# Fourth layer's turned queries copied from a place that a register holds, and a first norm that waits for the tokens alone, in a four-layer transformer on eight cores

## The chip, the cores and the metric

One Trainium2 chip, eight cores, one launch of the same program on each. Four cores share a batch row: each of them works out the row's first three layers in full, and the fourth layer for its own 256 of the 1024 tokens. The metric is the device time in microseconds of the slowest core.

## The reference

Four layers, each an attention and a feed-forward part, on x of 2 x 1024 x 128 float32. The change acts in two places: the normalization ahead of the first layer, and the position scores of the fourth layer's attention (16 heads of 8).

```python
def _layernorm(x, axis=-1, eps=1e-05):
    m = jnp.mean(x, axis=axis, keepdims=True)
    v = jnp.var(x, axis=axis, keepdims=True)
    return (x - m) / jnp.sqrt(v + eps)

# fourth layer's attention
def _relative_shift(pos_score):
    B, Hh, S1, S2 = pos_score.shape
    padded = jnp.concatenate([jnp.zeros((B, Hh, S1, 1), pos_score.dtype), pos_score], axis=-1)
    padded = padded.reshape(B, Hh, S2 + 1, S1)
    return padded[:, :, 1:].reshape(B, Hh, S1, S2)
p = (pe @ Wp).reshape(S, H, dh)
content = jnp.einsum('bihd,bjhd->bhij', q + u_bias, k)
pos = jnp.einsum('bihd,jhd->bhij', q + v_bias, p)
pos = _relative_shift(pos)
attn = jax.nn.softmax((content + pos) * scale, axis=-1)
```

The shift takes, for a query i, the scores of query i for the keys up to i, and those of query i + 1 for the keys behind i + 1.

## The kernel before

The program is a row of stages, each a block in which the five engines run their own instruction lists and meet at semaphores. In the first stage SyncE loads the tokens and the first layer's weights, waits for all of them, and the next stage then takes the norm. In the fourth layer's attention a head has two steps of 128 queries each; GpSimd turns the head's position queries by sines and cosines into two versions of 257 columns (`rot[..][0]`, `rot[..][1]`), and TensorE multiplies them with a table of sines and cosines. For the three shares of 256 keys that other cores own, a core uses the one or the other version throughout, shifted by a column for the second: which one depends on the core, and since all cores run one program, the choice is made by factors 0 and 1 that are loaded as data (`before`). ScalarE writes version 0 times its factor into `chosen`, VectorE adds version 1 times its factor, and TensorE waits for `chosen_made` at the first step of a head. VectorE does this for the next head at the second step of each head, ahead of that step's mask, row maximum and the transpose of the previous step's exponentials.

Of the kernel before, what the change touches and what calls it, by code (L numbers as in the profile page):

```python
# [5 lines left out]
ALU = mybir.AluOpType  # L6
ACT = mybir.ActivationFunctionType
AX = mybir.AxisListType
F32 = mybir.dt.float32
# [70 lines left out]
    c.sems.clear()  # L80


def load_phase(c, x_dram, loads):


    nc = c.nc
    with ExitStack() as ctx:
        loaded = c.sem(ctx, "inputs_loaded")
        zeroed = c.sem(ctx, "ident_zeroed")
        made = c.sem(ctx, "ident_made")  # L90
        block = ctx.enter_context(nc.Block())

        @block.sync
        def _(sp):
            sp.dma_start(c.x[:, :, :], x_dram.rearrange("b (u p) d -> p (b u) d", p=P)).then_inc(loaded, 16)
            for dst, src in loads:
                sp.dma_start(dst, src).then_inc(loaded, 16)
            sp.wait_ge(loaded, 16 * (1 + len(loads)))

        @block.gpsimd  # L100
        def _(pool):
            nc.gpsimd.memset(c.ident[:, :], 0.0).then_inc(zeroed, 1)
            pool.wait_ge(zeroed, 1)
            nc.gpsimd.affine_select(out=c.ident[:, :], in_=c.ident[:, :], compare_op=ALU.not_equal, fill=1.0,
                                    base=0, pattern=[[-1, P]], channel_multiplier=1).then_inc(made, 1)
            pool.wait_ge(made, 1)


def norm_phase(c, tag, src, out, outT, gain=None, shift=None):


    nc = c.nc
    with ExitStack() as ctx:
        stats = c.sb(ctx, f"{tag}_stats", [P, NT, 6], F32)
        mv = c.sb(ctx, f"{tag}_mv", [P, NT, 2], F32)
        rstd = c.sb(ctx, f"{tag}_rstd", [P, NT], F32)
        stat = c.sem(ctx, f"{tag}_stat")
        aggr = c.sem(ctx, f"{tag}_aggr")
        var_eps = c.sem(ctx, f"{tag}_var_eps")
        root = c.sem(ctx, f"{tag}_root")  # L120
        normed = c.sem(ctx, f"{tag}_normed")
        turned = c.sem(ctx, f"{tag}_turned")
        kept = c.sem(ctx, f"{tag}_kept")
        block = ctx.enter_context(nc.Block())

        @block.vector
        def _(dve):
            for t in range(NT):
                nc.vector.bn_stats(stats[:, t, :], src[:, t, :]).then_inc(stat, 1)
            dve.wait_ge(stat, NT)  # L130
            for t in range(NT):
                nc.vector.bn_aggr(mv[:, t, :], stats[:, t, :]).then_inc(aggr, 1)
            dve.wait_ge(aggr, NT)
            nc.vector.tensor_scalar(rstd[:, :], mv[:, :, 1], EPS, None, ALU.add).then_inc(var_eps, 1)
            dve.wait_ge(root, 1)
            nc.vector.reciprocal(rstd[:, :], rstd[:, :]).then_inc(var_eps, 1)
            dve.wait_ge(var_eps, 2)
            for t in range(NT):
                nc.vector.tensor_scalar(out[:, t, :], src[:, t, :], mv[:, t, 0:1], rstd[:, t:t + 1],
                                        ALU.subtract, ALU.mult).then_inc(normed, 1)  # L140

        @block.tensor
        def _(pe):
            for g in range(NC):
                pe.wait_ge(normed, 4 * (g + 1))
                for j in range(4):
                    t = 4 * g + j
                    last = nc.tensor.transpose(c.psum[:, g, j * P:(j + 1) * P], out[:, t, :], c.ident[:, :])
                last.then_inc(turned, 1)

        @block.scalar
        def _(act):
            act.wait_ge(var_eps, 1)
            nc.scalar.activation(rstd[:, :], rstd[:, :], ACT.Sqrt).then_inc(root, 1)
            for g in range(NC):
                act.wait_ge(turned, g + 1)
                dst = outT[:, g * CH:(g + 1) * CH]
                if gain is None:
                    nc.scalar.activation(dst, c.psum[:, g, :], ACT.Copy).then_inc(kept, 1)
                else:  # L160
                    nc.scalar.activation(dst, c.psum[:, g, :], ACT.Identity, scale=gain, bias=shift).then_inc(kept, 1)
            act.wait_ge(kept, NC)
# [79 lines left out]
def attention_pos_phase(c, tag, q_dram, k_dram, v_dram, heads_out, pos):  # L242
# [19 lines left out]
    with ExitStack() as ctx:  # L262
# [10 lines left out]
        sums_at = [c.sb(ctx, f"{tag}_sums_at{j}", [P, FOLD, BLOCK], F32) for j in range(2)]  # L273
        out_parts = [c.sb(ctx, f"{tag}_out_parts{j}", [P, ROWS], F32) for j in range(2)]
        recip = [c.sb(ctx, f"{tag}_recip{j}", [ROWS, QS], F32) for j in range(2)]
        rot = [[c.sb(ctx, f"{tag}_rot{r}_{j}", [P, UC], F32) for r in range(2)] for j in range(NR)]
        chosen = [c.sb(ctx, f"{tag}_chosen{j}", [P, OTHERS, NQ], F32) for j in range(NR)]
        unit_rows = [c.sb(ctx, f"{tag}_unit_rows{j}", [P, 2, UC], F32) for j in range(2)]
        spun = [c.sb(ctx, f"{tag}_spun{r}", [P, 2, UC], F32) for r in range(2)]
# [5 lines left out]
        unit_kept = c.sem(ctx, f"{tag}_unit_kept")  # L285
        unit_spun = c.sem(ctx, f"{tag}_unit_spun")
        unit_added = c.sem(ctx, f"{tag}_unit_added")
        before_taken = c.sem(ctx, f"{tag}_before_taken")
        chosen_made = c.sem(ctx, f"{tag}_chosen_made")
        scores_ready = c.sem(ctx, f"{tag}_scores_ready")  # L290
        side_ready = c.sem(ctx, f"{tag}_side_ready")
# [108 lines left out]
        def _(pe):  # L400
            def scores(n, head, u):
# [17 lines left out]
                for half in range(2):  # L419
# [3 lines left out]
                    if half == 0:  # L423
# [1 line left out]
                        if edge < NQ:  # L425
                            nc.tensor.matmul(out[:, edge:NQ], rotated[1][:, later], pos["table"][:, edge:NQ], start=False, stop=False)
                        if u == 0:
                            pe.wait_ge(chosen_made, head + 1)
                    for share in range(max(lo // NQ, 1), hi // NQ):
                        keys = slice(share * NQ, (share + 1) * NQ)  # L430
                        last = nc.tensor.matmul(out[:, share * NQ - lo:(share + 1) * NQ - lo], chosen[head % NR][:, share - 1, rows],  # L431
# [55 lines left out]

        @block.vector
        def _(dve):
            def choose(head):  # L490

                later = slice(1, NQ + 1)
                dve.wait_ge(unit_added, 2 * (head + 1))
                for x in range(OTHERS):
                    dve.wait_ge(before_taken, OTHERS * head + x + 1)
                    part = chosen[head % NR][:, x, :]
                    made = nc.vector.scalar_tensor_tensor(part, rot[head % NR][1][:, later], pos["before"][:, OTHERS + x:OTHERS + x + 1],  # L497
                                                          part, ALU.mult, ALU.add)
                made.then_inc(chosen_made, 1)

            def side(n, u):

                dve.wait_ge(side_ready, n + 1)
# [32 lines left out]
                                        ALU.mult).then_inc(head_done, 1)  # L536

            def step(n, head, u):
                if u == QT - 1 and head + 1 < HB:
                    choose(head + 1)  # L540
                top(n, u)
                if n + 1 < TILES:
                    side(n + 1, (n + 1) % QT)
                if n > 0:
                    turn(n - 1)

            choose(0)
            side(0, 0)
            every_step(step)
            turn(TILES - 1)  # L550
# [3 lines left out]

        @block.scalar
        def _(act):
            def take_before(head):
                act.wait_ge(unit_added, 2 * head + 1)
                after(act, scores_ready, QT * (head - NR + 1))
                for x in range(OTHERS):  # L560
                    nc.scalar.activation(chosen[head % NR][:, x, :], rot[head % NR][0][:, 0:NQ], ACT.Copy, scale=pos["before"][:, x:x + 1])\  # L561
                        .then_inc(before_taken, 1)

            def exps(n, head, u):
                act.wait_ge(max_ready, n + 1)
# [19 lines left out]

            def step(n, head, u):
                if u == 0 and head + 1 < HB:
                    take_before(head + 1)
                exps(n, head, u)
                if head + AHEAD < HB:  # L590
                    keep_unit(head + AHEAD, u)
# [2 lines left out]
            for head in range(2):  # L594
                for r in range(2):
                    keep_unit(head, r)
            take_before(0)
            for r in range(2):
                keep_unit(2, r)
            every_step(step)  # L600
# [905 lines left out]
        c.nc.tensor.matmul(bank[:, 0:P], c.ident[:, :], c.ident[:, :], start=True, stop=True)  # L1506


def layer0(c, w, loads, held, scratch_fills):


    nc = c.nc
# [5 lines left out]
    scale = c.sb(held, "l0_scale", [P, 2], F32)  # L1518
    weights = c.sem(held, "l0_ffn_weights")
    late = LateLoads(c, held, loads, scratch_fills)  # L1520
    norm_phase(c, "l0_norm", c.x, c.xn, c.xnT)
    with ExitStack() as ctx:
        vh = c.sb(ctx, "l0_vh", [P, 1, HB * UT * DH], F32)
        q_dram = nc.dram_tensor("l0_q_dram", [HB, NPART, DH, S], BF16).ap()
# [1 line left out]
        with ExitStack() as prep:  # L1526
# [6 lines left out]

            @block.tensor
            def _(pe):
                for m in range(3 * NC):
                    side, g = divmod(m, NC)
                    after(pe, kept, m - 7)
# [24 lines left out]
            def _(dve):  # L1563
                for n in range(len(split.halves)):
                    split.part_steps(dve, n)
                nc.vector.tensor_tensor(w0[:, :], w["l0_k0"][:, 0, :].bitcast(U8), w["l0_k0"][:, 1, :].bitcast(U8), ALU.subtract).then_inc(weights, 1)
                nc.vector.tensor_scalar(scale[:, 0:1], w["l0_s"][:, 0:1], 4.0, None, ALU.mult).then_inc(weights, 1)
                nc.vector.tensor_scalar(scale[:, 1:2], w["l0_s"][:, 1:2], 2.0, None, ALU.mult).then_inc(weights, 1)
# [538 lines left out]
def layer3(c, w, wT, a):  # L2107
# [5 lines left out]
    with ExitStack() as ctx:  # L2113
# [9 lines left out]
        with ExitStack() as prep:  # L2123
# [74 lines left out]
            def _(sp):  # L2198
# [5 lines left out]
                split.store_steps(sp, drams)  # L2204
                sp.wait_ge(stored, split.store_count() + 16 * (B * NPART + 1))
        pos = {"q_dram": drams[2], "w_dram": w_dram, "table": w["pos_table"], "spin": spin, "fold": w["fold"],
               "masks": w["pos_masks"], "before": w["before"], "v_stored": v_stored}
        attention_pos_phase(c, "l3_att", drams[0], drams[1], v_dram, heads_out, pos)
        project_own_phase(c, "l3_out", heads_out, w["l3_o"][:, :], w["l3_bo"])
    experts(c, w, wT)  # L2210
# [206 lines left out]
def core_constants(share):  # L2417
# [17 lines left out]
    for u in range(QT):  # L2435
# [6 lines left out]
        "pos_spin": spin.astype(np.float32),  # L2442
        "pos_masks": masks,
        "own": np.tile((np.arange(SHARES) == share).astype(np.float32), (P, 1)),
        "before": np.tile(np.array(others + [not x for x in others], np.float32), (P, 1)),
    }


def build(nc, a, out, layers=4):
    with ExitStack() as ctx:  # L2450
# [88 lines left out]
        load("pos_table", [P, S], F32, a["pos_table"])  # L2539
        load("pos_masks", [P, QT, 2, P + 1], I32, a["pos_masks"])  # L2540
        load("own", [P, SHARES], F32, a["own"])
        load("before", [P, 2 * (SHARES - 1)], F32, a["before"])
        load("lower", [P, E * E], F32, a["lower"])
        load("quarters", [P, 3 * DH], F32, a["quarters"])
        load("fold", [P, BLOCK + P // BLOCK], F32, a["fold"])
# [1 line left out]
        with ExitStack() as raw:  # L2547
# [8 lines left out]
            bias_scratch, band_scratch = [[nc.dram_tensor(f"l1_{s}_scratch{j}", [UT, P * PITCH], F32).ap() for j in range(2)]  # L2556
                                          for s in ("bias", "band")]
            scratch_fills = [(x, 0.0) for x in bias_scratch] + [(x, NOWHERE) for x in band_scratch]
            load_phase(c, a["L0_attn_input_sequence"], loads[:first])
            with ExitStack() as held:  # L2560
                layer0(c, w, loads[first:], held, scratch_fills)
            weights_phase(c, w, wT, turned_weights)
        if layers > 1:
            layer1(c, w, wT, bias_scratch, band_scratch)
# [50 lines left out]
```

## Time and profile before

| what | value |
|---|---|
| time, median of 3 runs | 1052.99 us (1038.73, 1052.99, 1088.91) |
| profiled execution: its own time, its span | 1041.71 us, 1039.6 us |
| spans of the eight cores | 1026.6 to 1039.6 us |
| busy over the whole span: TensorE, VectorE, ScalarE, GpSimd | 855.5, 672.4, 576.4, 160.2 us |
| tokens' load (512 KB), from issue at 0.74 us to landing | 4.9 us |
| last of the first layer's small loads, to landing | 5.5 us |
| `chosen` by ScalarE, x48: first to last start | 850.5 to 983.2 us |
| matmuls on `chosen`, x192: first to last start | 854.3 to 992.3 us |
| one addition by VectorE into `chosen`: shortest, median, longest | 443, 857, 2109 ns |

The profile is of one execution, on the slowest core (core 5). The span runs from the first to the last instruction. Busy time of an engine counts its compute instructions. The idle time that a row names is the wait just ahead of its instructions. The fourth layer's attention lies between about 850 and 995 us, and the norm of the first layer in the first 19 us.

### The profile page before, as it was taken

What the parts mean: (1) busy time and instruction counts of PE and PEld (TensorE: products, weight loads), DVE (VectorE), ACT (ScalarE), POOL (GpSimd) and SP (SyncE); (2) the same over time, 40 slices, a digit from 0 to 9 for tenths busy, and PEclk for the clock granted to TensorE, in tenths of its full rate; (3) what the DMA queues carried; (4) which work ended last, traced back from release to release, by engine and by line L of the source; (5) the groups of instructions that cost most, each with busy time, mean ns of one, the idle gap of its engine ahead of it and who ended that gap; (6) DMA issues with size and microseconds to landing.
All of it is one profiled execution on the core that took longest, in us unless ns stands there. A gap on an engine that the chain in (4) does not pass through costs nothing. (4 is left out here: it accounts for less than half of the span.)

```text
span 1039.6 us, 18952 instructions; the slowest of 8 cores (1026.6 to 1039.6 us)
## 1 busy us (share of the span) xinstructions
PE 855.5 (82%) x7097; PEld 488.5 (47%) x7097; DVE 672.4 (65%) x1149; ACT 576.4 (55%) x1131; POOL 160.2 (15%) x342
## 2 busy tenths in 40 slices
PE   3499999999896268999999999996489338888858
PEld 2033333333453034666666666654357226666645
DVE  2778888882004365677778788823444639999954
ACT  2067777778324235777888888772233324444422
POOL 0100000000000300000101001000000046677510
PEclk9589999999996555899999999996789669999979
DMA  2214345520000476697788786510000031111100
GB/s 58 84 56 123 114 137 158 149 81 13 1 0 2 160 221 190 188 267 227 215 264 267 236 278 208 188 63 1 0 1 1 28 111 49 46 44 44 36 2 6
DMA packets 117371, 112.09 MB, mean 108 GB/s; under 512 B 20880, under 2 KB 104896, under 8 KB 117280
## 3 DMA queue, kind: packets, MB, share of 16 engines
q1 hardware_dynamic: 115216, 110.36, 35.3%
q8 instruction: 57, 0.93, 0.4%
q10 hardware_dynamic: 2064, 0.52, 0.2%
q14 instruction: 34, 0.28, 0.1%
HBM read 64.72 MB, written 45.91 MB: 106 GB/s over the span
## 5 line engine op out<-in xcount | busy, mean ns | idle before, releaser
L1345 DVE TENSOR_REDUCE l_att_negmax<-psum 128x1 f32<-128x1024 f32 x128 | 155.8, 1224 | 43.9 <-PE psum L1266 43.9
L1392 ACT ACTIVATE l_att_probsT<-psum 128x512 f32<-128x512 f32 x256 | 148.9, 597 | 45.9 <-PE psum L1285 44.1
L992 DVE TENSOR_REDUCE l_att_negmax<-psum 128x1 f32<-128x1024 f32 x128 | 156.7, 1225 | 4.4
L990 DVE TENSOR_TENSOR psum<-psum,l_att_bias 128x256 f32<-128x256 f32 (+1 forms) x128 | 52.4, 409 | 86.0 <-PE psum L862 63.9
L1036 ACT ACTIVATE l_att_probsT<-psum 128x512 f32<-128x512 f32 x156 | 93.2, 601 | 23.7 <-PE psum L883 20.0
L1285 PE MATMUL psum<-l_att_qb,l_att_kb 75*128 75x512 bf16 x256 | 97.5, 384 | 0.3
L1266 PE MATMUL psum<-l_att_ka,l_att_qa 72*128 72x512 bf16 x256 | 83.2, 409 | 14.7 <-DMA l_att_ka<-l_k_dram 12.5
L1299 PE MATMUL psum<-l_att_probsT,l_att_v 128*32 128x256 f32 x1024 | 81.6, 391 | 0.3 <-issue 0.2
L569 ACT ACTIVATE l_att_probs<-psum,l_att_negmax 128x1024 f32<-128x1024 f32 x32 | 35.6, 1114 | 75.1 <-DVE l_att_negmax L517 75.0
L878 PE MATMUL psum<-ident,l_att_windows 128*128 128x128 f32 x352 | 70.7, 291 | 5.7 <-DMA l_att_q<-l_att_max_rows 4.3
L1048 ACT ACTIVATE l_att_windows<-psum,l_att_negmax 128x256 f32<-128x256 f32 (+1 forms) x128 | 58.9, 460 | 18.4 <-DVE l_att_negmax L992 18.4
L369 POOL TENSOR_TENSOR l_att_spun<-l_att_unit_rows,l_spin 128x514 f32<-128x514 f32 x32 | 37.5, 1192 | 177.8 <-ACT l_att_unit_rows L575 177.8
L883 PE MATMUL psum<-l_att_q,l_att_k_last 75*64 75x128 bf16 (+4 forms) x240 | 63.7, 289 | 0.3
L883 PE MATMUL psum<-l_att_q,l_att_k_first 75*64 75x128 bf16 (+4 forms) x240 | 63.8, 290 | 0.0
L1063 ACT ACTIVATE l_att_bias_rows<-psum 128x512 f32<-128x512 f32 x64 | 38.1, 596 | 45.8 <-PE psum L938 44.7
L862 PE MATMUL psum<-l_att_k_last,l_att_q 72*128 72x512 bf16 (+4 forms) x208 | 61.8, 362 | 0.8 <-ACT l_att_windows L1048 0.8
L431 PE MATMUL psum<-w_pos_table,l_att_chosen 128*128 128x256 f32 x192 | 54.7, 394 | 6.2 <-DVE l_att_chosen L497 6.2
L497 DVE SCALAR_TENSOR_TENSOR l_att_chosen<-l_att_rot,w_before,l_att_chosen 128x256 f32<-128x256 f32 x48 | 48.5, 1064 | 13.3 <-ACT l_att_chosen L561 13.3
L878 PEld LDWEIGHTS psum<-ident,l_att_windows 128*128 128x128 f32 x352 | 44.9, 147 | 23.7 <-ACT l_att_probsT L1036 6.0
L1285 PEld LDWEIGHTS psum<-l_att_qb,l_att_kb 75*128 75x128 bf16 x256 | 24.5, 96 | 61.8 <-ACT l_att_probsT L1392 37.9
L862 PE MATMUL psum<-l_att_k_first,l_att_q 72*128 72x512 bf16 (+4 forms) x160 | 43.6, 323 | 7.5 <-ACT l_att_windows L1048 7.3
L907 PE MATMUL psum<-l_att_probsT,l_att_v 128*32 128x256 f32 (+1 forms) x760 | 47.1, 360 | 0.0
(377 smaller groups left out, 1569.0 us busy)
## 6 DMA issues: line engine op xcount, KB each, us to landing
l_bias_scratch<-l_att_bias_rows SPq DMA_DIRECT2D x16, 1024.0 KB, 9.6
l_att_bias<-l_bias_scratch SPq DMA_DIRECT2D x16, 1024.0 KB, 10.1
l_band_scratch<-l_att_windows SPq DMA_DIRECT2D x32, 512.0 KB, 5.2
l_att_band<-l_band_scratch SPq DMA_DIRECT2D x16, 1024.0 KB, 7.7
l_bias_scratch<-l_fill SPq DMA_DIRECT2D x8, 384.0 KB
l_band_scratch<-l_fill SPq DMA_DIRECT2D x8, 384.0 KB
l_att_qa<-l_q_dram SPq DMA_DIRECT2D x16, 144.0 KB
l_att_ka<-l_k_dram SPq DMA_DIRECT2D x16, 144.0 KB
```

Of the source, the lines that this page charges most:

```text
L431: last = nc.tensor.matmul(out[:, share * NQ - lo:(share + 1) * NQ - lo], chosen[head % NR][:, share - 1, rows], pos["table"][:, keys], sta ...
L862: last = nc.tensor.matmul(score_bank[n % 2][:, half, k0 - lo:k1 - lo], q[jq][0:STACK, u * P:(u + 1) * P], k[0:STACK, k0:k1], start=True, s ...
L878: done = nc.tensor.transpose(out[:, u * P - lo:(u + 1) * P - lo], rows[:, x0:x0 + P], c.ident[:, :])
L883: done = nc.tensor.matmul(out[keys, q0 - lo:q1 - lo], k, q[jq][:, q0:q1], start=True, stop=True)
L992: nc.vector.tensor_reduce(negmax[head % 2][:, u:u + 1], flat, AX.X, ALU.max, negate=True).then_inc(maxed, 1)
L1036: nc.scalar.activation(probsT[n % NP][:, half * CH:(half + 1) * CH], turned_bank[half], ACT.Exp).then_inc(probs_ready[half], 1)
L1048: nc.scalar.activation(windows[head % NW][:, u, x0:x0 + w1 - w0], score_bank[n % 2].rearrange("p a n -> p (a n)")[:, w0:w1], ACT.Identity, ...
L1266: last = nc.tensor.matmul(score_bank[s % 2][:, h, :], qa[j][0:ROWS, u * P:(u + 1) * P], ka[j][0:ROWS, h * CH:(h + 1) * CH], start=True, st ...
L1285: nc.tensor.matmul(turned_bank[h], kb[j][:, t * P:(t + 1) * P], qb[j][:, h * CH:(h + 1) * CH], start=True, stop=True).then_inc(turned_read ...
L1299: done = nc.tensor.matmul(out_bank[x * QUAD:(x + 1) * QUAD, cols], v[j][:, t, :], probsT[s % NP][:, x * FOUR:(x + 1) * FOUR], start=(t == ...
L1345: nc.vector.tensor_reduce(negmax[j][:, u:u + 1], score_bank[s % 2].rearrange("p a n -> p (a n)"), AX.X, ALU.max, negate=True).then_inc(max ...
L1392: nc.scalar.activation(probsT[s % NP][:, h * CH:(h + 1) * CH], turned_bank[h], ACT.Exp).then_inc(probs_ready[h], 1)
```

## The change

First, the two versions of a head lie side by side in one tile of 514 columns. Where each other share's queries start in it (column 0, or column 258, which is version 1 without its first column) is loaded as an integer, read into a ScalarE register at the start of the stage, and used as the address of one ScalarE copy. VectorE's three additions per head are gone, and so is the semaphore between the two engines. Second, the first layer's weights are issued by ScalarE's queue beside the tokens' load on SyncE's; the first stage no longer waits for either. The norm waits for the tokens, and the first projections wait for the weights.

```diff
-def load_phase(c, x_dram, loads):
+def load_phase(c, x_dram, loads, x_loaded, loaded):
...
         @block.sync
         def _(sp):
-            sp.dma_start(c.x[:, :, :], x_dram.rearrange("b (u p) d -> p (b u) d", p=P)).then_inc(loaded, 16)
+            sp.dma_start(c.x[:, :, :], x_dram.rearrange("b (u p) d -> p (b u) d", p=P)).then_inc(x_loaded, 16)
+
+        @block.scalar
+        def _(act):
             for dst, src in loads:
-                sp.dma_start(dst, src).then_inc(loaded, 16)
-            sp.wait_ge(loaded, 16 * (1 + len(loads)))
+                act.dma_start(dst, src).then_inc(loaded, 16)
...
         @block.vector
         def _(dve):
+            if src_loaded is not None:
+                dve.wait_ge(src_loaded, 16)
             for t in range(NT):
                 nc.vector.bn_stats(stats[:, t, :], src[:, t, :]).then_inc(stat, 1)
...
-        rot = [[c.sb(ctx, f"{tag}_rot{r}_{j}", [P, UC], F32) for r in range(2)] for j in range(NR)]
+        both = [c.sb(ctx, f"{tag}_rot{j}", [P, 2 * UC], F32) for j in range(NR)]
+        rot = [[x[:, r * UC:(r + 1) * UC] for r in range(2)] for x in both]
...
                         if u == 0:
-                            pe.wait_ge(chosen_made, head + 1)
+                            pe.wait_ge(chosen_made, OTHERS * (head + 1))
...
-            def choose(head):
-
-                later = slice(1, NQ + 1)
-                dve.wait_ge(unit_added, 2 * (head + 1))
-                for x in range(OTHERS):
-                    dve.wait_ge(before_taken, OTHERS * head + x + 1)
-                    part = chosen[head % NR][:, x, :]
-                    made = nc.vector.scalar_tensor_tensor(part, rot[head % NR][1][:, later], pos["before"][:, OTHERS + x:OTHERS + x + 1],
-                                                          part, ALU.mult, ALU.add)
-                made.then_inc(chosen_made, 1)
...
             def step(n, head, u):
-                if u == QT - 1 and head + 1 < HB:
-                    choose(head + 1)
                 top(n, u)
...
         @block.scalar
         def _(act):
-            def take_before(head):
-                act.wait_ge(unit_added, 2 * head + 1)
+            picks = [act.value_load(pos["picks"][0:1, x:x + 1], min_val=0, max_val=UC + 1) for x in range(OTHERS)]
+
+            def choose(head):
+
+                act.wait_ge(unit_added, 2 * (head + 1))
                 after(act, scores_ready, QT * (head - NR + 1))
                 for x in range(OTHERS):
-                    nc.scalar.activation(chosen[head % NR][:, x, :], rot[head % NR][0][:, 0:NQ], ACT.Copy, scale=pos["before"][:, x:x + 1])\
-                        .then_inc(before_taken, 1)
+                    nc.scalar.activation(chosen[head % NR][:, x, :], both[head % NR][:, bass.ds(picks[x], NQ)], ACT.Copy)\
+                        .then_inc(chosen_made, 1)
...
             def step(n, head, u):
                 if u == 0 and head + 1 < HB:
-                    take_before(head + 1)
+                    choose(head + 1)
                 exps(n, head, u)
...
             @block.tensor
             def _(pe):
+                pe.wait_ge(first_loaded, first_count)
                 for m in range(3 * NC):
...
                 for n in range(len(split.halves)):
                     split.part_steps(dve, n)
+                dve.wait_ge(first_loaded, first_count)
...
-        "before": np.tile(np.array(others + [not x for x in others], np.float32), (P, 1)),
+        "picks": np.array([[0 if x else NQ + 2 for x in others]], np.int32),
```

## Rows read from the trace of the kernel before

**Rows 1.** Groups by line, 852 to 995 us: count, busy us, mean ns; idle, releaser.
```profile
L431 PE MATMUL psum<-w_pos_table,l_att_chosen 128*128 128x256 f32 x192 | 54.7, 394 | 6.2 <-DVE l_att_chosen L497 6.2
L497 DVE SCALAR_TENSOR_TENSOR l_att_chosen<-l_att_rot,w_before,l_att_chosen 128x256 f32<-128x256 f32 x48 | 48.5, 1064 | 13.3 <-ACT l_att_chosen L561 13.3
...
L561 ACT ACTIVATE l_att_chosen<-l_att_rot,w_before 128x256 f32<-128x256 f32 x45 | 19.5, 503 | 1.1 <-POOL l_att_rot L374 1.1
...
L469 PE MATMUL psum<-l_att_ps,l_att_ws 72*128 72x257 bf16 x27 | 7.7, 283 | 15.9 <-ACT l_att_unit_rows L575 15.9
```

**Rows 2.** Busy us by engine in two stretches of 25 us inside the attention.
```profile
905.00:930.00 25.00, 20.04 (x261) 15.19 (x262) 24.69 (x37) 11.59 (x27) 16.28 (x16) 1.00 0.19 51
930.00:955.00 25.00, 20.57 (x261) 15.36 (x259) 24.73 (x36) 10.81 (x26) 16.75 (x17) 1.00 0.16 45
```
The columns are the length, then TensorE, its weight loads, VectorE, ScalarE and GpSimd, then the granted clock, the DMA share and GB/s.

**Rows 3.** Timeline of the first 26 us: start, length, engine, line, idle before.
```profile
11.24 1.64 DVE L129 BATCH_NORM_STATS2 l_norm_stats<-x 128x6 f32<-128x128 f32 x8 [11.24 <-PEq L87]
...
18.69 5.26 PE L1540 MATMUL psum<-xnT,w_l_qkv 128*128 128x512 f32 x8 [1.11 <-PEq L113]
```

More of the change, by code:

```diff
@@ L80, in recycle_phase @@
     c.sems.clear()
-def load_phase(c, x_dram, loads):
+def load_phase(c, x_dram, loads, x_loaded, loaded):
     nc = c.nc
     with ExitStack() as ctx:
-        loaded = c.sem(ctx, "inputs_loaded")
         zeroed = c.sem(ctx, "ident_zeroed")
@@ L106, in _, with norm_phase @@
             pool.wait_ge(made, 1)
-def norm_phase(c, tag, src, out, outT, gain=None, shift=None):
+def norm_phase(c, tag, src, out, outT, gain=None, shift=None, src_loaded=None):
     nc = c.nc
@@ L287, in attention_pos_phase @@
         unit_added = c.sem(ctx, f"{tag}_unit_added")
-        before_taken = c.sem(ctx, f"{tag}_before_taken")
         chosen_made = c.sem(ctx, f"{tag}_chosen_made")
@@ L545, in step @@
                     turn(n - 1)
-            choose(0)
             side(0, 0)
@@ L596, in _ @@
                     keep_unit(head, r)
-            take_before(0)
+            choose(0)
             for r in range(2):
@@ L1506, in warm_up, with layer0 @@
         c.nc.tensor.matmul(bank[:, 0:P], c.ident[:, :], c.ident[:, :], start=True, stop=True)
-def layer0(c, w, loads, held, scratch_fills):
+def layer0(c, w, loads, held, scratch_fills, x_loaded, first_loaded, first_count):
     nc = c.nc
@@ L1520, in layer0 @@
     late = LateLoads(c, held, loads, scratch_fills)
-    norm_phase(c, "l0_norm", c.x, c.xn, c.xnT)
+    norm_phase(c, "l0_norm", c.x, c.xn, c.xnT, src_loaded=x_loaded)
     with ExitStack() as ctx:
@@ L2206, in layer3 @@
         pos = {"q_dram": drams[2], "w_dram": w_dram, "table": w["pos_table"], "spin": spin, "fold": w["fold"],
-               "masks": w["pos_masks"], "before": w["before"], "v_stored": v_stored}
+               "masks": w["pos_masks"], "picks": w["picks"], "v_stored": v_stored}
         attention_pos_phase(c, "l3_att", drams[0], drams[1], v_dram, heads_out, pos)
@@ L2541, in build @@
         load("own", [P, SHARES], F32, a["own"])
-        load("before", [P, 2 * (SHARES - 1)], F32, a["before"])
+        load("picks", [1, SHARES - 1], I32, a["picks"])
         load("lower", [P, E * E], F32, a["lower"])
@@ L2558, in build @@
             scratch_fills = [(x, 0.0) for x in bias_scratch] + [(x, NOWHERE) for x in band_scratch]
-            load_phase(c, a["L0_attn_input_sequence"], loads[:first])
+            x_loaded = c.sem(ctx, "x_loaded")
+            first_loaded = c.sem(ctx, "first_weights_loaded")
+            load_phase(c, a["L0_attn_input_sequence"], loads[:first], x_loaded, first_loaded)
             with ExitStack() as held:
-                layer0(c, w, loads[first:], held, scratch_fills)
+                layer0(c, w, loads[first:], held, scratch_fills, x_loaded, first_loaded, 16 * first)
             weights_phase(c, w, wT, turned_weights)
```

## The prediction

> In the fourth layer's attention VectorE sets the pace: it is busy 24.7 of every 25 us, TensorE 20.0 to 20.6 [rows 2]. VectorE's additions into `chosen` take 48.5 us there, 1064 ns each [rows 1], and the change removes them all. ScalarE's copies stay as many (503 ns each); it has 13 of 25 us idle [rows 1, 2], so a wait for both turned versions in place of one should not show.
>
> Not all of the 48.5 us comes back. Without its additions VectorE needs about 16 of 25 us, and TensorE becomes the limit. What TensorE can win is its own idle time, 4.4 to 5.0 us in 25. By name, it waits 6.2 us for `chosen` and 15.9 us for ScalarE's kept queries, which trail the row maximum that stands behind the additions on VectorE [rows 1]. That is 22.1 us in the stage. The chain from scores to maximum, exponential and kept queries remains, and GpSimd is busy 16.5 of 25 us, so I take 17 us of it. The lead-in of the stage, where ScalarE's copy and VectorE's additions follow one another before TensorE starts, gives an estimated 1.5 us more.
>
> At the start the statistics begin at 11.24 us, when all loads are in, and the first projection at 18.69 us [rows 3]. The tokens were issued at 0.74 us and landed 4.9 us later. Now they share the DMA engines with the weights from the first moment, so I let the norm start near 7 us. The weights, from a second queue, should be in by 11 us, ahead of the projection's new place near 14.5 us. All that follows is a chain, so some 4 us are won.
>
> Sum: 17 + 1.5 + 4 = 22.5 us off an undisturbed 1041, about 1018 us. The 2% line lies close to this.
>
> The strongest way to the other side: copies with a register address stall ScalarE for over a microsecond each, exponentials and kept queries come late in every head, and the time ends near 1055 us. A weaker miss is more likely: TensorE's wait for kept queries stays, and only 10 us are won, near 1031 us.
>
> I predict 1018 us, range 1006 to 1034; faster by over 2%: 0.62, within 2%: 0.35, slower: 0.03.

## The result and the profile after

| | before | after |
|---|---|---|
| time, median | 1061.99 us, 4 runs (1038.73 to 1088.91) | 1013.56 us, 4 runs (1010.94 to 1020.35) |
| ratio to before | | 0.9712 (95% interval 0.9656 to 0.9767) |
| profiled execution: its own time, its span | 1041.71, 1039.6 us | 1014.07, 1012.0 us |
| spans of the eight cores | 1026.6 to 1039.6 us | 997.2 to 1012.0 us |

The kernel is 2.9% faster. In some executions the cores of a die run at a lower clock and take longer; the median of before holds such executions, so the ratio, which is formed without them, is the number to go by.

Where the time came from is seen best in the starts of a few lines, read for each core and averaged over the eight (us from the start of the span):

| first start of | before | after | gained so far |
|---|---|---|---|
| first projection | 18.5 | 14.0 | 4.5 |
| second layer's attention, first matmul | 363.3 | 359.5 | 3.8 |
| fourth layer, first matmul on `chosen` | 849.8 | 845.4 | 4.4 |
| fourth layer, last matmul on `chosen` | 987.9 | 955.8 | 32.1 |
| experts, first matmul | 1006.7 | 975.0 | 31.7 |

From the first to the last matmul on `chosen` ("the stretch" from here on) every core took 138.0 to 138.1 us before and 109.8 to 110.9 us after: 27.6 us less on average. It is by far the larger part. This is the row of the line of these matmuls, then that of ScalarE's copies, after the change, on its slowest core (first and last start at the end):

```profile
L434 PE MATMUL psum<-w_pos_table,l_att_chosen x192: 377/378/634, 853.2 to 963.1; 128*128 128x256 f32 x192
L553 ACT ACTIVATE l_att_chosen<-l_att_rot x48: 402/415/418, 849.7 to 953.2; 128x256 f32 x48
```

Groups by line of the fourth layer's attention, 852 to 965 us, after (they answer to [rows 1]):

```profile
L434 PE MATMUL psum<-w_pos_table,l_att_chosen 128*128 128x256 f32 x192 | 52.4, 381 | 0.0
...
L553 ACT ACTIVATE l_att_chosen<-l_att_rot 128x256 f32 x45 | 15.4, 414 | 1.6 <-POOL l_att_rot L377 1.6
L472 PE MATMUL psum<-l_att_ps,l_att_ws 72*128 72x257 bf16 x26 | 7.3, 279 | 1.1 <-ACT l_att_unit_rows L567 1.1
```

TensorE's wait for `chosen` is gone (6.2 us before), and the one for the kept queries fell from 15.9 to 1.1 us. ScalarE's copies with a register address take 414 ns where those with a factor took 503. Busy time by engine after, same columns as [rows 2]: TensorE, its weight loads, VectorE, ScalarE, GpSimd, clock:

```profile
880.00:905.00 25.00, 25.00 (x353) 19.66 (x353) 21.24 (x37) 14.39 (x36) 19.08 (x22) 1.00 0.24 62
905.00:930.00 25.00, 25.00 (x353) 19.56 (x352) 21.32 (x35) 13.59 (x34) 20.56 (x23) 1.00 0.21 57
930.00:955.00 25.00, 25.00 (x352) 19.63 (x350) 21.46 (x38) 13.84 (x34) 18.04 (x21) 1.00 0.21 54
```

The two engines have changed places: TensorE has no gap left in these slices, VectorE has 3.6 us free in 25. A head now takes 7.1 us (ScalarE's copies start at 896.04 and again at 903.15 us), where it took 9.13 (VectorE's additions started at 903.49 and again at 912.62 us).

The start after the change, which answers to [rows 3], timeline of the slowest core:

```profile
0.74 0.46 SPq L94 DMA_DIRECT2D x<-in_L_attn_input_sequence  x1
0.74 0.43 ACTq L99 DMA_DIRECT2D w_l_qkv<-in_L_attn_w_qkv  x1
...
7.08 1.64 DVE L132 BATCH_NORM_STATS2 l_norm_stats<-x 128x6 f32<-128x128 f32 x8 [7.08 <-DMA x<-in_L_attn_input_sequence]
...
14.54 5.38 PE L1533 MATMUL psum<-xnT,w_l_qkv 128*128 128x512 f32 x8 [1.10 <-PEq L114]
```

The statistics start 4.16 us earlier (11.24 before), and the projection 4.15 us earlier. The tokens' load itself became slower, 6.3 us to landing in place of 4.9; the weights' packets now run beside it, which is the likely reason.

### The profile page after: what moved, and what is told of

Same layout as the page of the kernel before. It is cut to its first block and busy times, and to the rows that moved or that the text cites. A ratio compares the mean times of both kernels' runs of the same rounds, so it can differ in the third digit from the quotient of the medians.

```text
span 1012.0 us, 18908 instructions; the slowest of 8 cores (997.2 to 1012.0 us)
## 1 busy us (share of the span) xinstructions
PE 849.5 (84%) x7097; PEld 486.1 (48%) x7097; DVE 628.0 (62%) x1101; ACT 573.3 (57%) x1131; POOL 151.9 (15%) x342
## 5 line engine op out<-in xcount | busy, mean ns | idle before, releaser
L1055 ACT ACTIVATE l_att_bias_rows<-psum 128x512 f32<-128x512 f32 x64 | 38.2, 597 | 48.5 <-PE psum L930 48.4
L434 PE MATMUL psum<-w_pos_table,l_att_chosen 128*128 128x256 f32 x192 | 52.4, 381 | 0.0
L930 PE MATMUL psum<-l_embk_stack,l_att_q 72*128 72x256 bf16 x128 | 29.4, 318 | 23.2 <-DMA l_att_q<-l_q_dram 18.4
```

## Why VectorE's additions were long: what the two traces say already

An addition took 443 ns at its shortest, 857 in the median and 2109 at its longest, for one and the same shape. The timeline of the kernel before, first GpSimd, then VectorE, in one head (start, length):

```profile
912.08 1.48 POOL L374 TENSOR_TENSOR l_att_rot<-l_att_spun 128x257 f32<-128x257 f32 x2
913.52 2.07 POOL L359 TENSOR_TENSOR l_att_v<-l_att_v_rows,w_fold 128x1024 f32<-128x1024 f32 x1
915.55 0.47 POOL L381 TENSOR_TENSOR l_att_sums_at<-l_att_rowsum,w_fold 128x64 f32<-128x64 f32 x1
```

```profile
911.46 1.24 DVE L524 STREAM_TRANSPOSE l_att_squares<-l_att_probs 128x1024 f32<-128x1024 f32 x1
912.62 3.25 DVE L497 SCALAR_TENSOR_TENSOR l_att_chosen<-l_att_rot,w_before,l_att_chosen 128x256 f32<-128x256 f32 x3
915.80 0.28 DVE L514 COPY_PREDICATED psum<-w_pos_masks,psum 128x129 f32<-128x129 int32 x1
```

The three additions took 3.25 us, all the time beside GpSimd's tensor operations, and the mask behind them starts 0.2 us after GpSimd's long one ends. In the last head GpSimd runs nothing beside them (its last operation there ends at 984.50 us), and the same three take 1.23 us:

```profile
985.60 1.23 DVE L497 SCALAR_TENSOR_TENSOR l_att_chosen<-l_att_rot,w_before,l_att_chosen 128x256 f32<-128x256 f32 x3
```

Over all eight cores, 40 of the 384 additions overlap no operation of GpSimd, and these took 442 to 480 ns. All 248 that took longer than 481 ns ended 277 to 287 ns after the end of a GpSimd operation that they overlapped: the last two of the three in the timeline ended at 913.84 and 915.87 us, GpSimd's operations at 913.56 and 915.59. The other 96 overlapped one and took no longer than 481 ns, as the first of these three (444 ns), so the overlap alone does not stretch an addition. The transpose keeps its 1.23 to 1.24 us wherever it falls. So the theory to test: VectorE's time a head sets the pace, and that time is long because GpSimd stretches the additions, which read two tensors from SBUF.

## Experiments

In all of them the time is compared with the kernel before on the same chip.

### The additions back, with nobody waiting for them

```diff
+            def more(head):
+                after(dve, extra_made, OTHERS * (head - 1))
+                for x in range(OTHERS):
+                    nc.vector.scalar_tensor_tensor(extra[head % 2][:, x, 0:NQ], pos["spin"][:, 0, 0, 0:NQ], pos["fold"][:, 0:1],
+                                                   pos["spin"][:, 0, 1, 0:NQ], ALU.mult, ALU.add).then_inc(extra_made, 1)
...
             def step(n, head, u):
+                if u == QT - 1 and head + 1 < HB:
+                    more(head + 1)
                 top(n, u)
```

> The changed kernel, with three additions of two SBUF inputs (128x256 float32) put back into VectorE's list where the old ones stood, one set for each head but the first, written to a scratch tile that nobody reads or waits for. Theory 1 (VectorE's time sets the pace, and GpSimd stretches additions of two SBUF inputs): they take 0.8 to 1.1 us each although alone they take 0.44, VectorE is again busy 24.7 of 25 us, the stretch from the first to the last matmul on chosen goes from 110 back to 136 to 139 us, and the ratio to the kernel before is 0.99 to 1.00. Rival A (the gain came from the handover ScalarE to VectorE to TensorE that is gone, not from VectorE's time): the stretch stays at 110 to 113 us, ratio 0.970 to 0.976.

Measured: ratio 0.9984 (0.9927 to 1.0042), the stretch 138.4 to 139.3 us on the eight cores. The additions, by their line, and VectorE's busy share (third of the engine columns) on the slowest core:

```profile
L499 DVE SCALAR_TENSOR_TENSOR l_att_extra<-l_spin,w_fold x45: 443/851/2176, 864.0 to 993.3; 128x256 f32<-128x256 f32 x45
```

```profile
905.00:930.00 25.00, 20.70 (x254) 15.71 (x253) 24.36 (x37) 11.97 (x30) 17.25 (x17) 0.93 0.18 49
```

The additions have much the durations of before (443, 857, 2109) though they read and write other tiles, and the whole gain is gone though no engine waits for their result. Rival A, the handover, falls.

One more difference has to be ruled out: TensorE's granted clock was lower here, 0.93 to 0.95 over the stretch on the eight cores, against 0.98 to 0.99 before. Two heads in a row on the slowest core, one at the full clock and one not (same columns):

```profile
909.76:918.89 9.13, 7.21 (x102) 5.56 (x101) 9.03 (x14) 3.98 (x11) 6.22 (x7) 1.00 0.17 45
918.89:928.44 9.55, 7.63 (x98) 5.90 (x97) 9.08 (x14) 4.30 (x12) 6.64 (x8) 0.87 0.17 44
```

At the full clock a head took 9.13 us, exactly as before the change, with VectorE busy for 9.03 of them. The clock is not what took the gain back.

### Three instructions as long as an addition alone

```diff
-                    nc.vector.scalar_tensor_tensor(extra[head % 2][:, x, 0:NQ], ...)
+                    nc.vector.tensor_reduce(extra[head % 2][:, x, 0:1], pos["table"][:, 0:275], AX.X, ALU.max).then_inc(extra_made, 1)
```

> As the run with three additions put back, but with three row maxima of one SBUF input each (128x275) in their place, sized to take the 0.44 us that an addition takes alone. Theory 1: GpSimd does not stretch them, 1.3 us a head; VectorE then needs about 7.4 us a head against TensorE's 7.1, the stretch is 112 to 117 us and the ratio 0.972 to 0.980. Rival B (three more instructions at this place cost what the old ones cost, GpSimd or not, since they delay each step's mask and maximum): the stretch is 130 us or more, ratio 0.99 or more.

Measured: four executions took 1015.71, 1034.01, 1034.39 and 1038.36 us (before on the same chip: median 1053.47 us), too far apart for a ratio. The stretch does not need the ratio: 111.0 to 112.1 us on every core, just below the 112 to 117 expected. The maxima by their line, and the busy times, on core 5:

```profile
L499 DVE TENSOR_REDUCE l_att_extra<-w_pos_table x45: 395/426/431, 844.1 to 945.1; 128x1 f32<-128x275 f32 x45
```

```profile
880.00:905.00 25.00, 24.91 (x353) 19.42 (x352) 24.24 (x49) 13.27 (x34) 19.46 (x21) 1.00 0.20 53
905.00:930.00 25.00, 24.91 (x348) 19.27 (x348) 24.05 (x44) 14.46 (x37) 19.57 (x21) 1.00 0.23 62
```

This instruction, with one SBUF input, is not stretched: 395 to 431 ns at the same place, with GpSimd busy 19.5 of 25 us. (It also writes one column in place of 256, and that was not varied by itself.) VectorE does 24.1 us of work in 25, and TensorE still has almost no gap. Three extra instructions a head cost the stage 1.2 us in all (111.6 against 110.4). Rival B falls.

### Three instructions as long as an addition beside GpSimd

The same edit with `0:930` in place of `0:275`.

> As the run before it, but the three row maxima have 930 columns each and take about 1.1 us, which is what an addition took on average in the kernel before (1064 ns). Theory 1: what counts is VectorE's time a head, whatever fills it: about 9.4 us a head, the stretch 138 to 143 us, ratio 0.995 to 1.005, as with the additions. Rival C (the additions cost the stage by slowing GpSimd, whose turned queries then come late): with one SBUF input GpSimd keeps its speed and the stretch stays clearly below that of the run with the additions, 125 us or less.

Measured: ratio 0.9968 (0.9936 to 1.0001), the stretch 139.1 to 140.7 us.

```profile
L499 DVE TENSOR_REDUCE l_att_extra<-w_pos_table x45: 1077/1107/1115, 868.2 to 997.8; 128x1 f32<-128x930 f32 x45
```

```profile
905.00:930.00 25.00, 19.60 (x291) 14.99 (x290) 24.69 (x37) 10.38 (x27) 14.84 (x16) 1.00 0.19 49
```

Work of another kind, unstretched, but of the same length, costs what the additions cost. Rival C falls too: GpSimd's turning additions run at full speed here (639 ns against 749 in the kernel before) and the stretch is no shorter for it. The clock was lower in this run too, 0.93 to 0.95 over the stretch, but a head at the full clock took 9.0 us here (904.7 to 913.7 us on the slowest core).

### The fourth layer's part alone

```diff
             sp.dma_start(c.x[:, :, :], ...).then_inc(x_loaded, 16)
-
-        @block.scalar
-        def _(act):
             for dst, src in loads:
-                act.dma_start(dst, src).then_inc(loaded, 16)
+                sp.dma_start(dst, src).then_inc(loaded, 16)
+            sp.wait_ge(x_loaded, 16)
+            sp.wait_ge(loaded, 16 * len(loads))
```

> The change in the fourth layer alone; the loads are again all on SyncE's queue and the first stage waits for all of them. If the two parts add up: first statistics at 11.2 us and first projection at 18 to 19 us as before, the stretch of the matmuls on chosen 110 us, and the time 4 us above that of the full change, ratio 0.974 to 0.977. If the early start is lost again on the way (rival D), the ratio is that of the full change, 0.971.

Measured: ratio 0.9683 (0.9613 to 0.9754), first projection at 18.3 us, the second layer's attention at 363.4 us, the stretch 109.8 to 110.9 us. The fourth layer's part alone gives the gain of the whole within what can be measured; the interval is too wide to tell 0.971 from 0.975.

### The start's part alone

The other half of the diff, on the kernel before.

> The change at the start alone: the weights of the first layer on ScalarE's queue beside the tokens, the norm waits for the tokens only; the fourth layer as before. If the early start is kept along the chain: first projection at 13 to 15 us in place of 17 to 19.5, the second layer's attention starts some 4 us earlier than before, the stretch of the matmuls on chosen stays 138 us, and the time is 4 us down, ratio 0.993 to 0.998, which the interval may not tell from 1. If it is lost on the way (rival D), the first projection is as early, but the second layer's attention starts where it did.

Measured: ratio 0.9971 (0.9912 to 1.0029), first projection at 14.4 us, the second layer's attention at 359.4 us, the stretch 137.6 to 138.1 us.

```profile
7.62 1.65 DVE L132 BATCH_NORM_STATS2 l_norm_stats<-x 128x6 f32<-128x128 f32 x8 [7.62 <-DMA x<-in_L_attn_input_sequence]
```

The 4 us are there at the second layer's start (359.4 against 363.3 us), and the ratio agrees with them, but its interval holds 1 as well, so the time does not show them. The reason lies in the second layer's attention. The time from its first to its last score matmul, over the eight cores of one profiled execution each, with the code of this layer the same in all:

| kernel | second layer starts | its attention lasts, by core |
|---|---|---|
| before | 361.9 to 364.7 us | 328.5 to 340.4 us |
| the full change | 357.6 to 362.4 | 331.9 to 343.6 |
| additions back, nobody waiting | 358.3 to 362.8 | 332.1 to 351.2 |
| long maxima | 358.8 to 361.7 | 335.1 to 353.3 |
| fourth layer's part alone | 362.4 to 364.3 | 329.8 to 351.2 |
| start's part alone | 357.4 to 362.0 | 335.8 to 346.9 |

## Why the prediction was right, and which step of it was too small

The forecast was 1018 us, range 1006 to 1034, faster by over 2% the likeliest; measured were 1013.56 us and a ratio of 0.971. The forecast added up to 22.5 us; the spans of the eight cores fell by 31.1 us on average.

**VectorE bounds the fourth layer's attention, and its additions are the part to remove: right, and the main cause.** VectorE was busy 24.7 of every 25 us there; from the first to the last matmul on the chosen queries every core took 138.0 us before and 110.4 us after. With three additions a head put back into VectorE's list, their result read by nobody, that stretch was 138.8 us again and the time that of before (ratio 0.998, 0.993 to 1.004). With row maxima of about the same length (1107 ns each) in their place it was 139.7 us. TensorE's granted clock was lower in these two runs (0.93 to 0.95 over the stretch, 0.98 to 0.99 before), but at the full clock too a head took 9.13 and 9.0 us there, where it took 9.13 before and 7.1 after. So neither the handover between the engines nor the addition as such counted, but VectorE's time a head.

**What the prediction left out: the additions were costly only beside GpSimd.** It took 48.5 us of additions at 1064 ns as given. In the last head, where GpSimd ran nothing beside them, three additions took 1.23 us together; sixteen such heads would be 19.7 us (an estimate of their own work), and the other 28.8 us are stretching. With three short row maxima a head of about 425 ns each (1.1 us together, close to the own work without the stretching), the time from the first to the last matmul on the chosen queries was 111.6 us, only 1.2 us above the full change. Of the 27.6 us gained, some 26 thus hang on the part of the additions' time that GpSimd added. That GpSimd was what added it rests on four things: the 40 additions on the eight cores that overlapped no GpSimd operation took 442 to 480 ns; all 248 that took more than 481 ns ended 277 to 287 ns after the end of a GpSimd operation that they overlapped; additions with other operands at the same place again took 443 to 2176 ns; and maxima with one SBUF input took 395 to 431 ns there. The Trainium skill, GPSIMD Engine Reference, section 1 Specifications, says that GpSimd's SBUF interfaces are shared with VectorE, with contention for VectorE instructions that have two SBUF inputs; by that rule and by these runs alike, the maximum was spared and the addition was not. A kernel with the additions kept and GpSimd moved away from them was not tried, so that this alone would have won the 26 us is likely, not shown.

**TensorE becomes the limit: right.** It was busy 25.00 of 25 us after, VectorE 21.3.

**The size was the miss: "I take 17 us of it", of 22.1 us of TensorE's named waits, and 1.5 us for the lead-in.** From the first to the last matmul on the chosen queries 27.6 us were gained, in place of 17. The lead-in gave less than its term: from GpSimd's first operation of the stage to the first such matmul it was 7.93 us before and 7.58 after, on average over the cores, so 0.35 us in place of 1.5. The waits were not shortened but all but removed (15.9 to 1.1 us for the kept queries, 6.2 to 0 for the chosen ones), and VectorE kept 3.6 us of slack in 25 and ScalarE 11. The doubt that the chain from scores to kept queries would hold TensorE back, for which the prediction took off 5 us, was unfounded. And TensorE's busy time between those matmuls, on the slowest cores, fell from 115.0 to 108.8 us for the same work (1446 and 1447 matmuls); those on the chosen queries took 394 ns on average before and 381 after. The named waits thus understated by 6 us what TensorE could win. That a matmul behind a wait shows up longer is the likely reason, but how the 6 us are made up was not taken apart; the granted clock has a part in it, since a core of the changed kernel with 0.98 in place of 1.00 there was busy 110.3 us.

**ScalarE's copies: right that nothing would show.** No cost of a register in the address is to be seen: they went from 503 to 414 ns. The factor that they read from SBUF before was dropped at the same time, so the two effects are not separated here; the Trainium skill, ScalarE: Activation LUTs, section What ACT_TABLE_LOAD costs, puts a pointer operand at about 93 ns, which is close to the 89 measured.

**The start: right in its trace, not to be seen in the time.** Forecast were a norm near 7 us and a first projection near 14.5; measured were 7.08 and 14.54 us on the slowest core. The tokens' load took 6.3 us to landing in place of 4.9 beside the weights. The Trainium skill, DMA: Bandwidth & Descriptors, section Issuing engines are not separate DMA queues, says that loads from several engines share the same 16 DMA engines; the longer landing fits that, and what was won is the wait for the weights, not bandwidth. With the start's part alone the second layer began at 359.4 us in place of 363.3, and the ratio was 0.997 (0.991 to 1.003). The second layer's attention, whose code is the same in all these kernels, lasts 328.5 to 353.3 us from core to core and kernel to kernel, and the slowest of eight cores is the metric: a spread of 25 us there hides 4 us. That the early start is worth 4 us at the end is therefore likely, not shown; with the fourth layer's part of the change alone the ratio was 0.968 (0.961 to 0.975), no worse than the 0.971 with both.

## What to carry to other kernels

Where VectorE bounds a stage, look at the shortest and the longest duration of each of its lines before pricing a removal: a wide spread in one shape is a reason to look at what another engine does at those moments, and here the stretched part was what came back. Count the new limit from a stretch in which that engine would have no gap, rather than by adding named waits; here the named waits came to 22 us and the gain to 27.6. And judge a saving of a few microseconds early in an eight-core program by when the next stages start, on all cores, since the total cannot show it.

## What was not expected of the hardware

An addition of 128x256 float32 with both inputs in SBUF took from 443 to 2176 ns beside GpSimd (442 to 480 ns with no GpSimd operation beside it), a row maximum with one SBUF input at the same place 395 to 431 ns. GpSimd pays too, but less: its own turning additions took 749 ns on average in the kernel before, 642 with short maxima and 639 with long ones. And VectorE could be filled to 24.1 of 25 us while TensorE stayed busy 24.9 of 25: in this pipeline a second engine almost as busy as the first cost 1.2 us in 110.
